# Attention and FP4 FFN block: the first attention unit's row maxima are taken during the FFN tiles, through a PSUM bank that the transposes leave idle

## Chip, cores and metric

One core of one Trainium2 chip runs the whole block. The metric is device microseconds of that core for one execution, as the median of several executions; lower is better.

## Reference

The input x is 2 x 2048 tokens of 256 features. The block adds two branches of the layer-normalised input to x:

```python
xn = layernorm(x)                                   # no affine
q, k, v = lora(xn, Wq..), lora(xn, Wk..), lora(xn, Wv..)   # 16 heads of 16
s = q @ k.T / sqrt(16) + slopes * (i - j) + causal_mask
attn = softmax(s) @ v @ Wp.T
fq = fp4_quant_dequant                              # blocks of 16, scale = max|.| / 6
h = silu(fq(xn) @ fq(w_gate).T) * (fq(xn) @ fq(w_up).T)    # 704 wide
out = x + attn + fq(h) @ fq(w_down).T
```

## The kernel before, in words

The program of each engine is written out by hand; engines meet through semaphores, and each engine runs its own instructions strictly in order. There are four stages.

**Preparation.** The weights are loaded, the LoRA products folded into the projections, and the FFN weights quantised and transposed.

**FFN tiles.** There are 32 tiles of 128 tokens, one software-pipelined step each (`tile_step` on PE, ACT, DVE and POOL, mostly inside hardware loops of two tiles). In step s PE runs, in this order: `turn_hq(s-2)` (six transposes of the quantised hidden tile into the PSUM banks `hid_a` and `hid_b`), `turn_xn(s+1)`, `gate(s)`, `down(s-2)`, `up(s)`, `turn_xq(s+1)` and `project_qkv(s+1)`. DVE adds the down product of tile s-2 to x (`add_ffn`, L1178), and then runs the eleven-step quantisation chain of the hidden tile s (`h_chain`, of which L1138 is step 1 and needs `up(s)`; L1157, L1159 and L1164 are steps 9 to 11), interleaved with that of x for tile s+2 (`x_chain`) and with the rest of q and k (L1173). Tiles 3 to 8 also carry three sums of the layer norm each (L1079). POOL takes three steps of the x chain and the low part of q and k (L487). ACT casts the high part of q and k (L932).

q and k are kept as three bf16 parts each, so that a bf16 product of 96 rows is as good as an f32 one. After each tile SP stores its three parts to a DRAM scratch (`store_parts`, L376, three DMAs). There are two buffers for the parts: L932 of tile s+2 waits until the store of tile s has landed. After tile 15, the last of the first batch element, SP issues `load_unit(0, 0)` between two of the stores: twelve DMAs of 256 KB (L384), each of which writes 16 partitions of `q_t` or `k_t` with 4 heads x 2048 tokens, that is 64 runs of 4 KB. `load_unit(0, 1)` follows when all tiles are stored.

**Attention.** There are eight units of one batch element and four heads; four groups of 512 queries each; in each group the steps run over blocks of 128 keys (40 steps in a unit). In a step PE computes the transposed scores of the next step (`scores`, L772, with the causal mask added in L775 on the diagonal), ACT takes their exponential (L1004), and PE weighs the values with it (L791). The softmax needs each row's maximum ahead of this. It comes from a separate product ("max" items, 160 in a unit, listed in `CHUNKS`): PE computes 128 queries x up to 512 keys (`max_scores`, L743), and DVE reduces them over the keys (L1244; on the diagonal L1250, with the mask). When a group of queries is complete, DVE takes the negated maximum (L1260), POOL splits it into three bf16 parts, PE transposes them ("neg" items, L751), DVE copies them (L1264) and SP loads them as three more rows of `q_t` (`load_neg`, L409, three DMAs). A group's scores wait for these rows (`neg_loaded`). Items go through a ring of three PSUM banks: PE waits until DVE has emptied the slot.

`unit_plan` spreads the items over the steps of a unit. A unit runs its own items from number 88 on, and then the first 88 of the next unit (`LEAD`). The first unit has no unit ahead of it. Its first 68 items (`FIRST_LEAD`) and two negs make up `LEAD_PLAN`, a loop of 70 items that runs between the FFN and the first scores. Inside it stand the last tile's `turn_hq`, its down product (ring items 10 to 15) and its `add_ffn` (after item 17). The first unit itself then runs 92 own items and the next unit's 88. At the start of every other unit SP issues `load_unit` of the unit after it, and any `load_neg` queues behind that.

**Output.** The projection with Wp, and eight stores.

Of the kernel before, what the change touches and what calls it, by code (L numbers as in the profile page):

```python
# [25 lines left out]
ds = bass.ds  # L26
# [53 lines left out]
FIRST_LEAD, LEAD = 68, 88  # L80
# [55 lines left out]
LEAD_PLAN = negs_after([("max", 0, q) for q in range(FIRST_LEAD)])  # L136
# [25 lines left out]
def block_kernel(nc, x, wq, aq, bq, wk, ak, bk, wv, av, bv, wp, w_gate, w_up, w_down, alibi, out):  # L162
# [3 lines left out]
    with ExitStack() as ctx:  # L166
# [68 lines left out]
        cursor[0] = 4 * qt_cols  # L235
# [13 lines left out]
        q_t = [take(qt_cols).bitcast(BF16).rearrange("p (h n) -> p h n", h=HPU) for _ in range(2)]  # L249
        k_t = [take(qt_cols).bitcast(BF16).rearrange("p (h n) -> p h n", h=HPU) for _ in range(2)]  # L250
        v_u = [take(TPB * HPU * VW).rearrange("p (t h d) -> p t h d", t=TPB, h=HPU) for _ in range(2)]
        probs = [take(HPU * GROUP).rearrange("p (h n) -> p h n", h=HPU) for _ in range(2)]
        o_t = sb("o_t", [P, GROUP])
# [15 lines left out]
        ones_in, pads_set = sem("ones_in"), sem("pads_set")  # L269
# [75 lines left out]
        def _(sp):  # L345
# [41 lines left out]
            with sp.Fori(0, TPB // 2) as k:  # L387
                for i in range(2):
                    store_parts(2 * k + i, i)

            for i in range(2):
                sp.wait_ge(qk_stored[i], 48 * (TPB // 2))
            for i in range(2):

                sp.dma_start(q_t[i][ROWS_S:ROWS_MAX], alibi[0:HPU, 3:6].rearrange("h c n -> c h n")).then_inc(ones_in, 16)
            load_unit(0, 0)
            with sp.Fori(TPB // 2, TILES // 2) as k:
                for i in range(2):
                    store_parts(2 * k + i, i)
            for i in range(2):  # L400
                sp.wait_ge(qk_stored[i], 48 * (TILES // 2))
            load_unit(0, 1)

            def load_neg(i, g, ring):

                sp.wait_ge(ring_taken, ring + 1)
                for part in range(3):
                    row = ROWS_MAX + part
                    sp.dma_start(q_t[i][row:row + 1, :, g * GROUP:(g + 1) * GROUP],  # L409
                                 neg_rows[part * HPU:(part + 1) * HPU, g, :]).then_inc(neg_loaded[g], 16)  # L410

            def unit(n, k, i, plan, load):
                if load:

                    sp.wait_ge(valued, n * NSTEP)
# [4 lines left out]

            for j, (kind, _, g) in enumerate(LEAD_PLAN):
                if kind == "neg":
                    load_neg(0, g, j)
            unit(0, 0, 0, PLAN_FIRST, False)
# [14 lines left out]
        def _(pool):  # L439
# [56 lines left out]
            tile_step(0, 0)  # L496
            quantise_weight(nc.gpsimd, "down", ON_POOL[-1])
            tile_step(1, 1)
            with pool.Fori(1, TILES // 2 - 1) as k:
                for i in range(2):  # L500
                    tile_step(2 * k + i, i)
            for i in range(2):
                low_of_qk(TILES - 2 + i, i)


            pool.wait_ge(ffn_added, TILES)
            pool.wait_ge(qk_stored[0], 48 * (TILES // 2))
            pool.wait_ge(qk_stored[1], 48 * (TILES // 2))
            for i in range(2):
                nc.gpsimd.memset(v_u[i][:, :, :, DH:VW], 1.0).then_inc(v_ones, 1)  # L510

# [21 lines left out]

            def unit(n, plan):
# [3 lines left out]

            for kind, _, what in LEAD_PLAN:
                if kind == "max" and what in GROUP_END:  # L540
                    split_neg(0, GROUP_END.index(what))
# [24 lines left out]
        def _(pe):  # L566
# [65 lines left out]
            def project_qkv(s):  # L632
# [7 lines left out]

                if not isinstance(s, int) or s >= 1:
                    pe.wait_ge(qk_rested, s)
# [45 lines left out]

# [670 lines left out]
```

## Time and profile before

| | |
|---|---|
| median of 3 runs | 1399.4 us (1395.36 to 1406.23) |
| the profiled execution's own time | 1394.05 us |
| its span, first to last instruction | 1392.3 us |
| mean granted TensorE clock | 0.961 of 2.4 GHz |
| busy in the span | PE 1318.2 us (95%), DVE 1122.1 (81%), ACT 816.5 (59%), POOL 224.3 (16%) |
| FFN tiles | about 43 to 422 us |
| lead of 70 items, first scores | 422.07 to 462.13 us |
| first attention unit | 462.13 to 581.61 us |
| second attention unit | 581.61 to 695.37 us |
| output | about 1340 to 1392 us |

All rows are of the one profiled execution. A busy share over the whole span mixes stages with different limits, so the rows further down are taken by stage. In rows of the timeline the columns are start and duration in us, engine, line, operation, tiles and count; a bracket gives the idle time of that engine just before, and what ended it. Rows of one engine overlap by their pipelining, so a piece's cost is the distance from one start to the next, not its duration.

### The profile page before, as it was taken

To read this page: it belongs to the slowest core of one execution; us is meant where nothing else is said; L and a number is where in the kernel's file an instruction comes from. 1 tells how busy PE (TensorE), PEld (TensorE's weight loads), DVE (VectorE), ACT (ScalarE), POOL (GpSimd) and SP (SyncE) were. 2 spreads that over 40 slices of the span, in tenths; PEclk is the share of its full clock that TensorE was granted. 3 is DMA by queue.
4 is the path that set the end of the run, shared out by engine and by line. 5 is a ranking of instruction groups with operands and counts; after the bars stand their busy time and mean duration, and the time that the engine had idled before them with its cause. 6 is when DMAs were issued, how large, how long until landed. Compare 5 with 4: busy or idle time off the path is not lost.

```text
span 1392.3 us, 28422 instructions
## 1 busy us (share of the span) xinstructions
PE 1318.2 (95%) x8036; PEld 658.7 (47%) x8036; DVE 1122.1 (81%) x2677; ACT 816.5 (59%) x1761; POOL 224.3 (16%) x314
## 2 busy tenths in 40 slices
PE   6799999799997999999999999999989999999998
PEld 4577777577773333333333333343333333334337
DVE  7979988588888899678978978988868887898603
ACT  2354555344441566766676666776657666666782
POOL 4634444244430000000000000000000000000002
PEclk7799999899996899999999999999999999999999
DMA  6011115511226000250070070061034007000003
GB/s 214 13 37 43 34 34 76 77 34 35 44 49 79 1 2 2 31 65 2 2 95 2 2 97 2 2 75 21 2 47 52 2 10 87 2 2 2 1 1 121
DMA packets 71595, 52.22 MB, mean 38 GB/s; under 512 B 53822, under 2 KB 64854, under 8 KB 71470
## 3 DMA queue, kind: packets, MB, share of 16 engines
q1 hardware_dynamic: 71470, 50.69, 22.1%
q8 instruction: 62, 1.02, 0.4%
q14 instruction: 63, 0.52, 0.2%
HBM read 33.51 MB, written 16.78 MB: 36 GB/s over the span
## 4 chain that ended last, share of the span: by engine, by line
PE 67%; issue 11%; DVE 9%; DMA 6%; POOL 4%; ACT 1%; SPq 0%; DVEq 0%; POOLq 0%; ACTq 0%
PE bank L791 17%; PE bank L743 17%; PE bank L772 14%; PE bank L652 5%; DMA arena<-neg_rows 4%; PE bank L681 3%; DVE chunk_max L1244 3%; PE bank L857 2%; POOL arena L487 2%; PE bank L645 2%; DVE bank L1250 2%; DMA qk_scratch<-arena 2%; PE bank L775 2%; PE bank L638 1%; PE bank L760 1%
## 5 line engine op out<-in xcount | busy, mean ns | idle before, releaser
L1004 ACT ACTIVATE arena<-bank 128x512 f32<-128x512 f32 (+3 forms) x1280 | 592.9, 543 | 303.3 <-PE bank L772 153.1
L1244 DVE TENSOR_REDUCE chunk_max<-bank 128x1 f32<-128x512 f32 x768 | 503.5, 685 | 63.6 <-PE bank L743 58.1
L743 PE MATMUL bank<-arena 99*128 99x512 bf16 (+3 forms) x1280 | 452.9, 362 | 12.3 <-DVE chunk_max L1250 7.6
L772 PE MATMUL bank<-arena 102*128 102x512 bf16 (+3 forms) x1280 | 413.1, 355 | 13.4 <-DMA arena<-neg_rows 9.2
L791 PE MATMUL bank<-arena 128*32 128x512 f32 (+3 forms) x2560 | 302.2, 544 | 1.6 <-ACT o_t L1014 1.4
L743 PEld LDWEIGHTS bank<-arena 99*128 99x128 bf16 x1280 | 122.2, 98 | 358.9 <-DVE chunk_max L1244 181.7
L1250 DVE CUSTOM_DVE_ANT_0 bank<-bank,mask_row 128x128 f32<-128x128 f32 (+3 forms) x512 | 249.2, 497 | 34.4 <-PE bank L743 30.7
L772 PEld LDWEIGHTS bank<-arena 102*128 102x128 bf16 x1280 | 125.6, 99 | 103.8 <-ACT arena L1004 33.9
L525 POOL CAST neg_parts<-neg_max 128x16 bf16<-128x16 f32 x32 | 8.2, 256 | 829.6 <-DVE neg_max L1260 829.6
L775 PE MATMUL bank<-mask_col,ident_b 128*128 128x128 bf16 x512 | 105.2, 221 | 2.8 <-issue 2.8
L681 PE MATMUL bank<-wd_t,arena 128*128 128x256 f32 x384 | 93.8, 394 | 9.3 <-ACT arena L953 9.3
L791 PEld LDWEIGHTS bank<-arena 128*32 128x32 f32 x2560 | 51.1, 108 | 80.1 <-ACT arena L1004 46.5
L681 PEld LDWEIGHTS bank<-wd_t,arena 128*128 128x128 f32 x384 | 74.6, 198 | 19.9 <-ACT arena L953 9.8
L652 PE MATMUL bank<-wu_t,arena 128*128 128x512 f32 (+1 forms) x256 | 81.2, 460 | 0.0
L652 PE MATMUL bank<-wg_t,arena 128*128 128x512 f32 (+1 forms) x256 | 81.0, 459 | 0.0
L1250 DVE DVE_READ_ACCUMULATOR2_ANT chunk_max<- 128x1 f32 x512 | 72.0, 141 | 0.0
L775 PEld LDWEIGHTS bank<-mask_col,ident_b 128*128 128x128 bf16 x512 | 50.9, 99 | 33.2 <-issue 3.2
L645 PEld LDWEIGHTS bank<-arena,wqk_t 128*128 128x128 f32 x512 | 64.6, 198 | 1.9
L925 ACT COPY arena<-bank 128x256 f32<-128x256 f32 x32 | 11.9, 372 | 90.1 <-PE bank L629 90.1
L645 PE MATMUL bank<-arena,wqk_t 128*128 128x128 f32 x512 | 64.5, 281 | 0.0
L1269 DVE RECIPROCAL rden<-bank 128x16 f32<-128x16 f32 x32 | 8.2, 257 | 69.5 <-PE bank L760 69.5
L652 PEld LDWEIGHTS bank<-wu_t,arena 128*128 128x128 f32 x256 | 47.1, 191 | 32.3 <-issue 30.7
(122 smaller groups left out, 1264.9 us busy)
## 6 DMA issues: line engine op xcount, KB each, us to landing
arena<-qk_scratch SPq DMA_DIRECT2D x96, 256.0 KB
qk_scratch<-arena SPq DMA_DIRECT2D x96, 128.0 KB, 2.0
out_dram<-x_all SPq DMA_DIRECT2D x8, 512.0 KB, 2.9
x_all<-in_L_attn_x_dram SPq DMA_DIRECT2D x1, 2304.0 KB, 14.6
x_all<-in_L_attn_x_dram SPq DMA_DIRECT2D x1, 1536.0 KB, 10.9
arena<-neg_rows SPq DMA_DIRECT2D x96, 4.0 KB
arena<-alibi_dram SPq DMA_DIRECT2D x8, 96.0 KB
arena<-in_L_ffn_w_down_dram SPq DMA_DIRECT2D x1, 704.0 KB, 12.1
```

The costliest lines, as they stand in the source:

```text
L487: nc.gpsimd.tensor_tensor(qk_part[i][:, 2].rearrange("p j n -> p (j n)"), qk_rest[i], qk_part[i][:, 1].rearrange("p j n -> p (j n)"), ALU. ...
L645: last = nc.tensor.matmul(qk_ps[:, j * P:(j + 1) * P], wqk_t[:, c, j * P:(j + 1) * P], xn_t[:, c, :], start=(c == 0), stop=(c == EC - 1))
L652: last = nc.tensor.matmul(ps[:, lo:hi], xq_t[:, c, :], w[:, c, lo:hi], start=(c == 0), stop=(c == EC - 1))
L681: last = nc.tensor.matmul(down_ps, hq_t[:, c, :], wd_t[:, c, :], start=(c == 0), stop=(c == HC - 1))
L743: nc.tensor.matmul(ring_ps[slot][:, 0:keys], q_t[i][0:ROWS_MAX, h, t * P:(t + 1) * P], k_t[i][0:ROWS_MAX, h, c * GROUP:c * GROUP + keys], ...
L772: last = nc.tensor.matmul(score_ps[h][:, off:GROUP], k_t[i][0:ROWS_EXP, h, kb * P:(kb + 1) * P], q_t[i][0:ROWS_EXP, h, g * GROUP + off:(g ...
L775: last = nc.tensor.matmul(score_ps[h][:, off:off + P], ident_b[:], mask_col[:], start=False, stop=True)
L791: last = nc.tensor.matmul(val_ps[h * VW:(h + 1) * VW, off:GROUP], v_u[i][:, kb, h, :], probs[step % 2][:, h, off:GROUP], start=kb == 0, st ...
L857: last = nc.tensor.matmul(bank[:, 4 + i, 0:E], o_in_t[i][:, c * P:(c + 1) * P], wp_t[:, c, :], start=(c == 0), stop=(c == EC - 1))
L1004: nc.scalar.activation(probs[step % 2][:, h, off:GROUP], score_ps[h][:, off:GROUP], ACT.Exp).then_inc(exped, 1)
L1244: V.tensor_reduce(dst, ring_ps[slot][:, 0:keys], AX.X, ALU.max).then_inc(ring_taken, 1)
L1250: V.tensor_tensor_reduce(ring_ps[slot][:, 0:keys], ring_ps[slot][:, 0:keys], mask_row[:, GROUP - keys:GROUP], 1.0, -3.0e38, ALU.add, ALU.m ...
```

## The change

- `FIRST_LEAD` becomes 88, as in other units: the first unit is left with items 88 to 159 of its own (and the next unit's 88). Of items 0 to 87, the first 68, and the negs of groups 0 and 1, become 70 "early" items, and 20 stay in the lead.
- The early items have 81 places: in each of the tile steps 5 to 31, after `gate` (1), after `down` (2) and after `up` (3). `early_plan` spreads the 70 evenly over them. PE writes them into `hid_a`, the bank of the transposes, which is idle between the copy of `hq` and the next `turn_hq`. It is one bank: each early item waits until DVE has taken the one before (`early_taken`), and for `hq_copied`; `turn_hq(s)` waits until the early items up to step s+1 are taken.
- DVE takes the item of place 1 before step 10 of the chain of the tile before, that of place 2 after `add_ffn`, that of place 3 before step 2.
- q and k of the first unit are loaded by groups of 512 tokens, after tiles 3, 7, 11 and 15: four times twelve DMAs of 64 KB (64 runs of 1 KB each) in place of twelve of 256 KB. After tile 3 two DMAs of constant rows (`ones_in`) come first. The negs of groups 0 and 1 are split on POOL and loaded by SP in the steps after they fall due.
- Unit 1's q and k are loaded after the last `add_ffn`, at the start of unit 0, as in other units; before, this was during the lead. The arena is laid out so that unit 0's `q_t` and `k_t` and both `v_u` are clear of the FFN's working tiles.
- The copies of the first unit's values and the memset of `v_u` move into the FFN stage. The tile loops of PE, ACT, DVE, POOL and SP are unrolled. DVE waits for the constants at its start, where it waited ahead of the lead.

```diff
-FIRST_LEAD, LEAD = 68, 88
+FIRST_LEAD, LEAD = 88, 88
+EARLY_CHUNKS, EARLY_FROM, EARLY_PLACES = 68, 5, (1, 2, 3)
...
-LEAD_PLAN = negs_after([("max", 0, q) for q in range(FIRST_LEAD)])
+LEAD_PLAN = negs_after([("max", 0, q) for q in range(EARLY_CHUNKS, FIRST_LEAD)])
+def early_plan():
+    items = negs_after([("max", 0, q) for q in range(EARLY_CHUNKS)])
+    places = [(s, p) for s in range(EARLY_FROM, TILES) for p in EARLY_PLACES]
...
+        s, p = places[j * len(places) // len(items)]
...
@@ sync
+            for s in range(TILES):
+                store_parts(s, s % 2)
+                if s < TPB and s % TPG == TPG - 1:
+                    for i in range(2):
+                        sp.wait_ge(qk_stored[i], 48 * (s + 1) // 2)
...
+                    load_first(s // TPG)
+                for (at, _), (j, kind, g) in EARLY.items():
+                    if kind == "neg" and at == s - 1:
+                        sp.wait_ge(early_taken, j + 1)
+                        load_neg_rows(0, g)
...
+            sp.wait_ge(ffn_added, TILES)
...
-            unit(0, 0, 0, PLAN_FIRST, False)
+            unit(0, 0, 0, PLAN_FIRST, True)
@@ tensor, turn_hq
+                taken = sum(at <= s + 1 for at, _ in EARLY)
+                if taken:
+                    pe.wait_ge(early_taken, taken)
@@ tensor
+            def early_item(s, p):
...
+                pe.wait_ge(hq_copied, s - 1)
+                if j >= 1:
+                    pe.wait_ge(early_taken, j)
...
+                    nc.tensor.matmul(early_ps[:, 0:keys], q_t[0][0:ROWS_MAX, h, t * P:(t + 1) * P],
+                                     k_t[0][0:ROWS_MAX, h, c * GROUP:c * GROUP + keys], start=True, stop=True).then_inc(early_filled, 1)
...
                 if this:
                     gate(s)
+                early_item(s, 1)
                 if before and after:
                     down(s - 2)
+                early_item(s, 2)
                 if this:
                     up(s)
+                early_item(s, 3)
@@ vector
+            EARLY_IN = {10: 1, 2: 3}
+
             def tile_step(s, i, before=True, this=True, after=(True, True)):
                 if before:
                     add_ffn(s - 2)
+                early_item(s, 2)
                 for step in range(1, CHAIN + 1):
+                    if step in EARLY_IN:
+                        early_item(s + 1 if step == 10 else s, EARLY_IN[step])
                     if this and step != FLOORED:
                         h_chain(s, step)
```

## Rows read from the trace of the kernel before

**Rows 1.** Windows: busy us of each engine, granted clock, DMA share, GB/s.

```profile
270.00:404.00 134.00, 134.00 (x706) 105.73 (x705) 115.50 (x230) 65.62 (x132) 58.78 (x48) 1.00 0.16 34
422.07:462.13 40.06, 33.76 (x92) 11.88 (x92) 35.60 (x111) 4.70 (x11) 3.78 (x10) 0.59 0.49 56
```

**Rows 2.** Timeline of one FFN tile, PE and DVE alone.

```profile
336.44 0.89 DVE L1138 TENSOR_TENSOR arena<-bank,arena 128x704 f32<-128x704 f32 x1 [1.40 <-PE bank L652]
...
339.01 0.82 PE L675 MATMUL bank<-ident,arena 128*128 128x128 f32 x6
...
343.29 1.30 DVE L1159 SCALAR_TENSOR_TENSOR arena<-arena 128x704 f32<-128x704 f32 x1
...
344.85 2.53 PE L652 MATMUL bank<-wu_t,arena 128*128 128x512 f32 x8
...
347.48 0.89 DVE L1138 TENSOR_TENSOR arena<-bank,arena 128x704 f32<-128x704 f32 x1 [1.34 <-PE bank L652]
```

**Rows 3.** DVE's groups by form, 270 to 404 us: busy, mean ns, idle before.

```profile
L1159 DVE SCALAR_TENSOR_TENSOR arena<-arena 128x704 f32<-128x704 f32 x12 | 15.6, 1301 | 0.4
...
L1138 DVE TENSOR_TENSOR arena<-bank,arena 128x704 f32<-128x704 f32 x13 | 11.6, 891 | 18.6 <-PE bank L652 18.6
```

**Rows 4.** Timeline, step 1 of the chain in a tile that carries sums.

```profile
103.62 0.89 DVE L1138 TENSOR_TENSOR arena<-bank,arena 128x704 f32<-128x704 f32 x1 [0.41 <-PE bank L652]
```

**Rows 5.** Timeline around the load of unit 0, and DMA in a window of it.

```profile
228.84 5.46 SPq L384 DMA_DIRECT2D arena<-qk_scratch  x12
...
247.50 0.89 DVE L1138 TENSOR_TENSOR arena<-bank,arena 128x704 f32<-128x704 f32 x1 [1.34 <-PE bank L652]
...
260.45 0.59 ACT L932 CAST arena<-bank 128x512 bf16<-128x512 f32 x1 [11.47 <-DMA qk_scratch<-arena]
...
270.04 0.89 DVE L1138 TENSOR_TENSOR arena<-bank,arena 128x704 f32<-128x704 f32 x1 [2.13 <-PE bank L652]
...
244.00:248.00 4.00, 4.00 (x18) 2.87 (x17) 2.63 (x4) 0.88 (x3) 2.84 (x2) 1.00 1.05 124
```

**Rows 6.** The page's DMA issues: KB each, us to landing.

```profile
x_all<-in_L_attn_x_dram SPq DMA_DIRECT2D x1, 2304.0 KB, 14.6
```

**Rows 7.** Timeline of the lead and of the first scores.

```profile
428.52 0.63 PE L743 MATMUL bank<-arena 99*128 99x512 bf16 x1
...
429.80 0.31 PE L743 MATMUL bank<-arena 99*128 99x128 bf16 x1
...
434.45 0.41 DVE L1178 TENSOR_TENSOR x_all<-x_all,bank 128x256 f32<-128x256 f32 x1
...
462.13 0.63 PE L772 MATMUL bank<-arena 102*128 102x512 bf16 x1
```

**Rows 8.** DVE's groups by form in the lead, 422 to 462 us.

```profile
L1244 DVE TENSOR_REDUCE chunk_max<-bank 128x1 f32<-128x512 f32 x29 | 19.4, 685 | 0.0
```

**Rows 9.** Timeline of ACT: steps 14 and 20 of unit 0, then of unit 1.

```profile
500.55 2.23 ACT L1004 ACTIVATE arena<-bank 128x512 f32<-128x512 f32 x4 [0.44 <-PE bank L772]
...
521.37 2.30 ACT L1004 ACTIVATE arena<-bank 128x512 f32<-128x512 f32 x4 [1.38 <-PE bank L775]
...
621.14 2.23 ACT L1004 ACTIVATE arena<-bank 128x512 f32<-128x512 f32 x4 [1.15 <-PE bank L772]
...
638.97 2.08 ACT L1004 ACTIVATE arena<-bank 128x512 f32<-128x512 f32 x4 [0.78 <-PE bank L775]
```

**Rows 10.** Timeline, a full max product and what PE starts next.

```profile
467.78 0.38 PE L743 MATMUL bank<-arena 99*128 99x512 bf16 x1
468.00 0.27 PE L772 MATMUL bank<-arena 102*128 102x256 bf16 x1
```

**Rows 11.** Timeline at the start of unit 1: its loads and the rows of group 2.

```profile
582.99 5.67 SPq L384 DMA_DIRECT2D arena<-qk_scratch  x12
...
597.98 1.83 SPq L409 DMA_DIRECT2D arena<-neg_rows  x3
...
613.39 1.89 PE L772 MATMUL bank<-arena 102*128 102x512 bf16 x4 [2.83 <-DMA arena<-neg_rows]
```

More of the change, by code:

```diff
@@ L135 @@
 PLAN_FIRST, PLAN, PLAN_LAST = unit_plan(0), unit_plan(1), unit_plan(UNITS - 1)
-LEAD_PLAN = negs_after([("max", 0, q) for q in range(FIRST_LEAD)])
+LEAD_PLAN = negs_after([("max", 0, q) for q in range(EARLY_CHUNKS, FIRST_LEAD)])
+def early_plan():
+    items = negs_after([("max", 0, q) for q in range(EARLY_CHUNKS)])
+    places = [(s, p) for s in range(EARLY_FROM, TILES) for p in EARLY_PLACES]
+    out = {}
+    for j, (kind, _, what) in enumerate(items):
+        s, p = places[j * len(places) // len(items)]
+        group = CHUNKS[what][0] // TPG if kind == "max" else what
+        assert s >= TPG * (group + 1) + 1, (j, s)
+        out[s, p] = (j, kind, what)
+    assert len(out) == len(items)
+    return out
+EARLY = early_plan()
+EARLY_ITEMS = len(EARLY)
 A_TAIL = 10
@@ L385, in load_unit, with load_first, load_neg_rows @@
                 sp.dma_start(k_t[i][ROWS_S:ROWS_EXP], alibi[ds(k * HPU, HPU)].rearrange("h c n -> c h n")).then_inc(qk_loaded[i], 16)
[L387 to L406, printed above, removed]
+            def load_first(g):
+                for w, (tile, split) in enumerate(((q_t[0], SPLIT_Q), (k_t[0], SPLIT_K))):
+                    for r, part in enumerate(split):
+                        src = qk_scratch[part, w, 0:HPU * DH, g * GROUP:(g + 1) * GROUP]
+                        sp.dma_start(tile[r * DH:(r + 1) * DH, :, g * GROUP:(g + 1) * GROUP],
+                                     src.rearrange("(h d) n -> d h n", d=DH)).then_inc(first_loaded[g] if g < GROUPS - 1 else qk_loaded[0], 16)
+            def load_neg_rows(i, g):
                 for part in range(3):
@@ L493, in tile_step @@
                     x_chain(s + 2, i, step)
[L496 to L510, printed above, removed]
             def carry_wait(n):
@@ L532, in split_neg, with early_negs @@
                     ins.then_inc(neg_step, 1)
+            def early_negs(s):
+                for (at, _), (_, kind, what) in EARLY.items():
+                    if kind == "max" and what in GROUP_END and at == s - 1:
+                        split_neg(0, GROUP_END.index(what))
+            for s in range(TILES):
+                if s < TILES - 2:
+                    tile_step(s, s % 2)
+                else:
+                    low_of_qk(s, s % 2)
+                if s == 0:
+                    quantise_weight(nc.gpsimd, "down", ON_POOL[-1])
+                if s == 3:
+                    pool.wait_ge(wd_turned, HC)
+                    for i in range(2):
+                        nc.gpsimd.memset(v_u[i][:, :, :, DH:VW], 1.0).then_inc(v_ones, 1)
+                early_negs(s)
             def unit(n, plan):
@@ L720, in _ @@
             pe.wait_ge(wd_copied, HC)
-            tile_step(2, 0)
-            with pe.Fori(1, TILES // 2 - 1) as k:
-                tile_step(2 * k + 1, 1)
-                tile_step(2 * k + 2, 0)
+            for s in range(2, TILES - 1):
+                tile_step(s, s % 2)
             tile_step(TILES - 1, 1, after=False)
@@ L821, in _ @@
             pe.wait_ge(qk_rested, TILES)
-            for ring, (kind, _, what) in enumerate(LEAD_PLAN):
+            for ring, (_, _, what) in enumerate(LEAD_PLAN):
                 if ring == RING:
@@ L1030, in unit @@
                     if following and 2 <= step < 2 + GROUPS:
[L1032 removed]
+                        if not isinstance(n, int):
+                            act.wait_ge(valued, n * NSTEP)
                         values(k + 1 if i else k, 1 - i, step - 2)
[L1036 to L1042 removed]
+            act.wait_ge(v_copied, TILES)
+            unit(0, 0, 0, PLAN_FIRST, None, True)
             with act.Fori(0, UNITS // 2 - 1) as k:
```

185 lines of the change are left out of this document (104 added, 81 removed).

## The prediction

> **What bounds the kernel now.** I read the stages first, by windows. In the FFN tiles PE is busy 134.00 of 134.00 us at full clock, DVE 115.50 [rows 1]. The timeline of one tile says what that means: a tile lasts 11.04 us (336.44 to 347.48), and DVE ends each round by waiting 1.34 to 1.40 us for `up` [rows 2]. So PE sets the pace, and DVE has 18.6 us over 13 tiles to spare, 1.43 us a tile [rows 3]; in tiles 3 to 8, which carry the sums, only 0.41 [rows 4]. The lead is the opposite: of 40.06 us DVE works 35.60 and PE runs at a clock of 0.59 [rows 1], that is mostly at 1.2 GHz; ACT has nearly nothing to do. In unit 0 both PE and DVE are nearly full. Last I looked for holes in the FFN and found one: the load of unit 0 is issued at 228.84 in front of a store, ACT then waits 11.47 us for that store at 260.45, and step 1 of the chain comes 22.54 us after the one before (247.50 to 270.04) where a tile takes 11.04: 11.5 us lost [rows 5].
>
> **The change, part by part.** All sums are against the profiled execution's own 1394.05 us; the median of the runs shown is 1399.4, 5.35 above it, and I carry the difference over to that median.
>
> *Lead, removed.* The first score stands at 462.13 [rows 7]. What it cannot pass is the last `add_ffn`, which ended at 434.45 + 0.41 = 434.9. It stands behind 18 lead items. They were the small ones of groups 0 and 1 (5760 columns of keys) and become those of group 2 (8320). The 2560 more columns are 3.4 us at 685 ns for 512 [rows 8] if DVE alone set the pace there. But items 10 to 15 alternate with the down product, 1.28 us apart (428.52 to 429.80 [rows 7]), which is PE's pace and does not grow as much. Between 0 and 3.4 I take 1.5: first score at 436.5, gain 25.6 us (23.8 to 27.2). The other work of the lead (values on ACT, memset on POOL) goes into FFN tiles where both engines are half idle: 65.62 and 58.78 of 134 us [rows 1]. It costs nothing there; uncovered it would be at most the 4.70 and 3.78 us that they work in the lead [rows 1].
>
> *Unit 0, 20 items fewer.* From step 14 to step 20 unit 0 takes 20.82 us, unit 1 takes 17.83 us [rows 9]. By the plan the first has 36 items there and the second 28, so an item costs (20.82 - 17.83) / 8 = 0.37 us. 20 items: 7.5 us. Bounds: 20 x 0.2 = 4 if only PE's 0.22 us for 512 columns counts [rows 10], 12 if DVE's durations of up to 685 ns do [rows 8].
>
> *The load's hole, removed.* 11.5 us, if the four loads that replace it make none. SP has the time: twelve issues took 5.46 us [rows 5], and the next store comes a tile later. The data have the time if they go by bytes: 3.1 MB kept the queue at 124 GB/s [rows 5], so a quarter is 6.3 us. The old load and the store behind it took 228.84 to 260.45, 31.6 us, and the wait was 11.5 of these, so a load that is over in about 20 us is free. The shorter runs (1 KB, were 4 KB) are the unknown: x came in 1 KB runs, 2304 of them in 14.6 us [rows 6], by which 768 runs take 4.9 us. I take no stall. Queued behind SP's new waits (stores landed, `early_taken`) is only the next store. The first early item comes about one and a half tiles, 17 us, after the store of tile 3 is issued, and its data need about 12: 5.46 of issues and 6.3 of transfer.
>
> The Trainium skill, "DMA: Bandwidth & Descriptors", section "Measured (HBM→SBUF, 128 partitions, SWDGE, issued from GpSimd)", speaks against this part: it wants DMAs of 1 MiB and calls those under 64 KB dominated by their descriptors, and the change goes from 256 KB to 64 KB. By the fit under "Anatomy of one DMA" on that page, about 2.0 us and the bytes at 436 GB/s for each, twelve one after the other would take an estimated 26 us, over the 20 that are free, and by it the sum below would lose some 23 us. The rows of the old load show twelve DMAs in flight together, so I do not take it into the sum.
>
> *Early items on PE, added.* 68 products with 27,264 columns and 8 transposes of 128. A full product lets the next start after 0.22 us (467.78 to 468.00 [rows 10]); by columns that is 28,288 / 512 x 0.22 = 12.2 us. No row shows the seam between a bf16 product and an f32 one; each may expose some weight load. Below, nothing; above, the cold 0.63 us of a full product [rows 7], 0.4 x 70 = 28 more. The FFN runs at full clock, so I take 2 us: 14 us on a PE that is always busy, 0.52 us a tile over 27 tiles.
>
> *Early items on DVE, added.* The lead is nearly the same 70 items: 35.60 less two `add_ffn` of 0.41 is 34.8 us [rows 1, 7], 1.29 us a tile against 1.43 to spare. So DVE hides them, barely, and PE stays the bound. In tiles 5 to 8 there are 11 items, small ones, at about 0.4 us: 1.1 us a tile against 0.41, so DVE runs 0.7 over the old tile and 0.4 to 0.5 over PE's new one; 2 us in all. FFN stage: 16 us.
>
> *The single bank, waits added.* Behind a waiting early item on PE stands the whole tile. The tightest place is the second: PE writes it when it reaches `up`, at 344.85 in the old tile, some 0.4 us later in the new. It needs place 1 taken, which DVE does just before step 10: 343.29, and 0.65 us later for place 3, and 0.65 for the item itself, 344.6 [rows 2]. PE comes at 345.2: 0.6 us to spare, no wait. `turn_hq` needs place 3 taken, about 1.6 us after step 1 starts, and comes 2.6 us after it (339.01 [rows 2]), a little later in the new tile: no wait.
>
> DVE's steps 9 to 11 are drawn out where POOL works (1301 ns for step 10, 891 for step 1, equally wide [rows 3]), and place 1 falls just there. If the early item is held likewise, that is 0.41 us a tile more on DVE, and it is DVE that sets the pace. A rule bears on this: the Trainium skill, "SBUF — State Buffer", section "Who interferes with whom", says a VectorE instruction with at most one SBUF input does not contend with GpSimd. An early item reads PSUM and at most the mask; by the rule it is not held, and the sum stays. No row here shows such an item beside POOL's work.
>
> *Unit 1's load, moved into unit 0.* It now lies ahead of the negs of group 2, as in unit 1, where these landed 30.4 us after the load's issue (582.99 to 613.39) and held PE 2.83 us [rows 11]. Unit 0 reached step 14 38 us after its first score [rows 7, 9], step 12 at about 33. 0 to 3 us; I take 0.5. Unrolled loops: PE lost nothing to its loops (134.00 of 134.00 [rows 1]), so 0.
>
> **Sum:** -25.6 - 7.5 - 11.5 + 16 + 0.5 = -28 us: 1366 for a profiled execution, 1371 against the median.
>
> **Rivals.**
> *DVE becomes the bound.* For: it has 0.14 us a tile left by my sum. If each of 2.6 items costs its 0.7 us and a gap of 0.1, and POOL adds 0.41, a tile is 11.04 - 1.43 + 2.1 + 0.4 = 12.1 us: 29 us for the stage, net -15, 1384. Against: the lead's measured total.
> *Cheaper than thought.* Only the columns count (12) and unit 0 gives back DVE's 12 us: -37, 1362.
> *Slower: each group load takes as long as the whole one,* because it has the same 768 runs. Place: the stores behind it after tiles 3, 7, 11 and 15. Price: 11.5 us each, 46; net +18, 1417. It decides from a load of 20 us on; at 26 us each the change loses nearly everything. Against: rows 6.
> *PE waits in every tile and its clock falls,* as in the lead, where it waited and had 0.59 [rows 1]. From a tile of 11.04 + 44/27 = 12.7 us on the change loses; at a clock of 0.87 the 11.56 us become 13.3, 61 us: net +17, 1416. Against: 0.6 us of margin at place 2.
> *It doesn't do what it says:* the first scores do not come earlier, since the values, the rows of group 0 or the loads are late. Then only the hole and unit 0 remain: -19 + 16, 1396. Against: all of these are due tiles ahead.
>
> **How the numbers follow.** Forecast (1363 to 1380): 0.60. Cheaper: 0.13. DVE bound: 0.13. Loads: 0.06; clock: 0.04; late scores: 0.04. About 1% either way (14 us) is what a measurement of this kernel can tell. Faster by more: forecast, cheaper and half of the DVE case, less a little for what I have not seen: 0.76. Within 1%: the rest of the DVE case, late scores and some of what I have not seen: 0.15. Slower: most of the loads and the clock: 0.09. The range takes in the cheaper case and the DVE case with PE's dearer seams: 1353 to 1395.
>
> **What would show it.** Step 1 of the chain should come every 11.5 to 11.7 us in tiles 9 to 30, with PE busy throughout and DVE still waiting 0.1 to 0.4 us for `up`; no wait of ACT's L932 on a store; the first score under 2 us after the last `add_ffn` (was 27); unit 0 near 112 us (was 119.5). I am wrong if PE idles in the tiles, if tiles 4, 8, 12 and 16 have holes, or if step 12 of unit 0 waits long for its rows.

## The result and the profile after

The changed kernel takes 1361.0 us (median of 4 executions, 1360.6 to 1363.0) against 1398.7 before (1395.4 to 1406.2): ratio 0.973, 95% interval 0.970 to 0.976, 37.7 us less. The profiled executions stand at 1361.15 and 1394.05, 32.9 apart. The rest of the 37.7 is the place of the profiled execution among its fellows: before's lay 4.7 us under its median, after's 0.1 over.

Five points of the timelines cut the two spans into stages (starts, us; the last copy of `o_t` ends the units):

| stage | before | after | difference | forecast |
|---|---|---|---|---|
| up to step 1 of the chain in tile 5 | 114.65 | 115.23 | +0.6 | 0 |
| from there to step 1 in tile 31 | 299.29 | 303.13 | +3.8 | +4.5 |
| lead: to the first score | 48.19 | 21.05 | -27.1 | -25.6 |
| unit 0: to the last copy of `o_t` | 121.40 | 115.27 | -6.1 | -7.0 |
| units 1 to 7 | 768.62 | 764.58 | -4.0 | 0 |
| output | 40.15 | 40.14 | 0.0 | 0 |

The windows of the changed kernel: two rows that answer to [rows 1], then unit 0 and unit 1 (busy us of PE, weight loads, DVE, ACT, POOL; granted clock; DMA share; GB/s):

```profile
270.00:404.00 134.00, 134.00 (x695) 103.05 (x694) 120.32 (x261) 64.02 (x130) 60.28 (x52) 1.00 0.15 33
423.00:439.40 16.40, 11.51 (x40) 6.10 (x37) 13.88 (x30) 1.33 (x3) 0.00 (x0) 0.79 0.00 1
439.41:552.10 112.69, 110.09 (x724) 38.36 (x724) 93.34 (x241) 77.80 (x168) 4.03 (x16) 0.98 0.24 31
552.10:665.40 113.30, 108.60 (x742) 40.46 (x735) 92.41 (x236) 76.54 (x169) 4.04 (x16) 0.98 0.25 31
```

PE is still busy throughout these tiles. The timeline of the tile that stands in [rows 2], in the changed kernel, PE and DVE:

```profile
335.29 0.89 DVE L1198 TENSOR_TENSOR arena<-bank,arena 128x704 f32<-128x704 f32 x1 [1.38 <-PE bank L691]
...
341.99 0.68 DVE L1244 TENSOR_REDUCE chunk_max<-bank 128x1 f32<-128x512 f32 x1
342.59 0.87 DVE L1219 SCALAR_TENSOR_TENSOR arena<-arena 128x704 f32<-128x704 f32 x1
...
343.98 0.38 PE L746 MATMUL bank<-arena 99*128 99x512 bf16 x1
344.20 2.53 PE L691 MATMUL bank<-wu_t,arena 128*128 128x512 f32 x8
...
344.95 0.68 DVE L1244 TENSOR_REDUCE chunk_max<-bank 128x1 f32<-128x512 f32 x1
...
346.87 0.89 DVE L1198 TENSOR_TENSOR arena<-bank,arena 128x704 f32<-128x704 f32 x1 [1.24 <-PE bank L691]
```

The tile takes 11.58 us instead of 11.04. An early product on PE lets the next matmul start 0.22 us later (343.98 to 344.20). DVE still ends the round by waiting 1.24 us for `up` (L691), hardly less than in [rows 2], though it took two 0.68 us maxima. One reason is the tile itself, 0.54 us longer on PE, which gives DVE as much more time. Its groups by form, 270 to 404 us, show another:

```profile
L1244 DVE TENSOR_REDUCE chunk_max<-bank 128x1 f32<-128x512 f32 x18 | 12.2, 678 | 0.0
L1219 DVE SCALAR_TENSOR_TENSOR arena<-arena 128x704 f32<-128x704 f32 x12 | 11.7, 973 | 0.1
L1198 DVE TENSOR_TENSOR arena<-bank,arena 128x704 f32<-128x704 f32 x11 | 9.8, 891 | 12.3 <-PE bank L691 12.3
```

Step 10 of the chain (L1219) fell from 1301 ns [rows 3] to 973.

The load's hole: the four group loads on SP's queue, and two of ACT's high parts at the place where it waited 11.47 us for a store [rows 5]; the wait is now on PE's products:

```profile
96.05 5.81 SPq L419 DMA_DIRECT2D arena<-qk_scratch  x12
...
233.44 7.03 SPq L419 DMA_DIRECT2D arena<-qk_scratch  x12
...
245.92 0.59 ACT L1000 CAST arena<-bank 128x512 bf16<-128x512 f32 x1 [1.47 <-PE bank L684]
257.43 0.59 ACT L1000 CAST arena<-bank 128x512 bf16<-128x512 f32 x1 [1.47 <-PE bank L684]
```

The end of the lead, which answers to [rows 7], with ACT:

```profile
438.94 0.41 DVE L1238 TENSOR_TENSOR x_all<-x_all,bank 128x256 f32<-128x256 f32 x1
439.41 0.39 PE L843 MATMUL bank<-arena 102*128 102x512 bf16 x1 [0.53 <-DVE x_all L1238]
439.94 1.28 ACT L1075 ACT_TABLE_LOAD   x1 [11.36 <-PE bank L846]
...
441.88 0.34 PE L843 MATMUL bank<-arena 102*128 102x384 bf16 x1 [1.20 <-ACT arena L1075]
```

The first score follows the last `add_ffn` by 0.06 us. The load of Exp's table, which the old lead had covered, now stands behind that score and costs PE a wait of 1.20 us.

### The profile page after: what moved, and what is told of

The parts are those of the page before. It is cut to its first block, busy times and chain, and to the rows that moved or that the text cites. A ratio compares the mean times of both kernels' runs of the same rounds, so it can differ in the third digit from the quotient of the medians.

```text
span 1359.4 us, 27297 instructions
## 1 busy us (share of the span) xinstructions
PE 1299.2 (96%) x8036; PEld 657.4 (48%) x8036; DVE 1106.9 (81%) x2677; ACT 813.8 (60%) x1761; POOL 226.9 (17%) x314
## 4 chain that ended last, share of the span: by engine, by line
PE 82%; DVE 8%; DMA 4%; issue 3%; ACT 2%; POOL 1%; SPq 0%; DVEq 0%; ACTq 0%; POOLq 0%
PE bank L862 18%; PE bank L814 17%; PE bank L843 15%; PE bank L691 10%; PE bank L723 6%; DMA arena<-neg_rows 4%; PE bank L684 4%; PE bank L925 2%; PE bank L676 2%; DVE chunk_max L1244 2%; PE bank L846 2%; PE bank L717 1%; ACT arena L1075 1%; DVE bank L1249 1%; PE bank L831 1%
## 5 line engine op out<-in xcount | busy, mean ns | idle before, releaser
L814 PE MATMUL bank<-arena 99*128 99x512 bf16 (+3 forms) x1212 | 424.7, 355 | 8.8 <-DVE chunk_max L1249 5.7
L814 PEld LDWEIGHTS bank<-arena 99*128 99x128 bf16 x1212 | 115.7, 97 | 330.8 <-DVE chunk_max L1244 161.8
L691 PE MATMUL bank<-wu_t,arena 128*128 128x512 f32 (+1 forms) x256 | 81.2, 460 | 0.0
L691 PE MATMUL bank<-wg_t,arena 128*128 128x512 f32 (+1 forms) x256 | 81.0, 459 | 0.0
L723 PEld LDWEIGHTS bank<-wd_t,arena 128*128 128x128 f32 x384 | 73.2, 193 | 12.6 <-ACT arena L1021 1.2
L691 PEld LDWEIGHTS bank<-wu_t,arena 128*128 128x128 f32 x256 | 46.2, 190 | 34.0 <-issue 30.7
```

Source lines behind the costliest of these rows:

```text
L691: last = nc.tensor.matmul(ps[:, lo:hi], xq_t[:, c, :], w[:, c, lo:hi], start=(c == 0), stop=(c == EC - 1))
L723: last = nc.tensor.matmul(down_ps, hq_t[:, c, :], wd_t[:, c, :], start=(c == 0), stop=(c == HC - 1))
L814: nc.tensor.matmul(ring_ps[slot][:, 0:keys], q_t[i][0:ROWS_MAX, h, t * P:(t + 1) * P], k_t[i][0:ROWS_MAX, h, c * GROUP:c * GROUP + keys], ...
```

## The experiments

**The loads alone.**

```diff
- load_unit(0, 0)                          # after the stores of tile 15
+ load_first(s // TPG)                     # after those of tiles 3, 7, 11, 15
```

> The kernel before with one part of the change alone: SP loads unit 0's first operands in four groups of 512 tokens (48 transfers of 64 KB) behind the stores of tiles 3, 7, 11 and 15, where it was one load of twelve 256 KB transfers behind tile 15; SP's tile loop is unrolled for it. No early items, the lead as it was. My theory (a transfer of a quarter of the bytes is over before the next store needs the queue): the wait of 11.5 us of ACT on that store goes and nothing comes for it, 1387 us, ratio 0.992. Rival, each group load takes as long as the whole since it has as many runs: four holes instead of one, 1.025 or about 1433 us. Rival, the hole was due to something else in tile 18 (the hand-over of the LayerNorm's last part, for instance): it stays, ratio 1.000.

Measured 1386.5 against 1394.6 (ratio 0.9935, 0.991 to 0.996). The stage of the tiles takes 287.84 us instead of 299.29, 11.45 less: the hole and nothing but the hole. (The medians lie 8.1 us apart, 5.6 to 12.6 by the interval, which holds the 11.45.) ACT's line by itself, 85 to 300 us, waits for PE alone:

```profile
L939 ACT CAST arena<-bank x20: 586/586/587, 85.1 to 295.4; 128x512 bf16<-128x512 f32 x20
its engine sat idle before it (us, times) until:
  PE bank L650: 27.9, 20
```

With this kernel as the base, what the early items add to the tiles is 303.13 - 287.84 = 15.3 us; I had 16. A second kernel with the same tiles (the changed one with its units' loop unrolled, below) takes 303.09 there, so single executions can be compared by this stage.

**Small transfers, but not spread.**

```diff
- load_unit(0, 0)
+ for g in range(GROUPS):                  # all after tile 15
+     load_first(g)
```

> The kernel before with the same 48 transfers of 64 KB as in the run by groups, but all of them behind the store of tile 15, as the one load was. It tells the size of a transfer from its place. My theory (bytes queued ahead of the store count, not the size of a transfer): ACT waits on that store again, 11 us or, as SP now has 48 issues of 0.45 us to make (22 us) where it had twelve (5.5 us), up to 25 us; step 1 of the chain has one hole of 11 to 28 us, ratio 1.000 to 1.012. Rival (short transfers let the store through by themselves): no wait of ACT on the store, ratio 0.992 as by groups. Rival (short transfers are inefficient, each costs its 2 us): 48 of them one after the other 96 us, hole over 70 us, ratio 1.05.

One execution, 1391.4 us. SP's queue and ACT:

```profile
230.09 23.12 SPq L392 DMA_DIRECT2D arena<-qk_scratch  x48
253.26 10.30 SPq L377 DMA_DIRECT2D qk_scratch<-arena  x9
...
257.88 0.59 ACT L940 CAST arena<-bank 128x512 bf16<-128x512 f32 x1 [7.77 <-DMA qk_scratch<-arena]
```

The hole is back, so it is the place that makes it, not the size. It is smaller than with the one load: 6.5 us by step 1 of the chain against 11.5, and 7.77 by ACT's wait against 11.47, where I had expected 11 to 28. From the first issue to ACT's start it takes 27.8 us, of which 20.0 are free; with the one load 31.6 less 11.5 [rows 5], 20.1. That is the 20 us from which I had said a load costs. The 48 transfers take 0.48 us each to issue, and the store behind them has landed 4.7 us after the last: they overlap, they aren't served one by one.

**Who pays for the items.** Three kernels take the cost of one engine away or double it.

```diff
 take_max_of:  + if filled is early_filled: keys = P          (DVE, 128 columns)
 early_item:   + keys = P                                     (PE, 128 columns)
 early_item:   + nc.tensor.matmul(early_ps[:, 0:keys], ...)   (PE, twice)
```

> The changed kernel, with VectorE taking only the first 128 columns of each early product's maximum (it leaves out the rest of those maxima); PE computes all columns as before. The early items on DVE fall from about 0.68 to 0.3 us. My theory (PE sets the tile's time, DVE's work is hidden): step 1 of the chain still comes every 11.5 to 11.6 us in tiles 9 to 30, DVE waits 0.5 to 0.8 us longer for the up product, time within 3 us of 1361. If step 10 of the chain got shorter in the changed kernel because an early item that is not held by POOL stands before it, a shorter early item gives part of that back: step 10 between 0.97 and 1.3 us in the mean. Rival (DVE is the bound in part): the tile falls toward 11.04 us, 10 us or more faster, near 1350.

> The changed kernel with every early product computed for its first 128 columns of keys only (the maxima over the rest read stale data: part of the maxima is left out); DVE takes maxima of full width as before. 18560 columns fewer on PE. My theory (columns cost 0.22 us per 512): 8.0 us less in the tiles, 0.30 us a tile, step 1 every 11.3 us, DVE's wait for up 0.3 us shorter, time 1353. Rival (seams): the tile stays within 0.1 us of 11.6 us, time 1359 to 1361. Rival (DVE bound): no change of the tile and no wait of DVE for up left.

> The changed kernel with every early product issued twice on PE into the same bank (the second writes the same values); DVE's work unchanged. My theory (PE sets the tile's time and an early product costs its columns, 0.22 us for 512): 27264 more columns are 11.7 us more, step 1 of the chain 0.43 us a tile later, tiles 9 to 30 at 12.0 instead of 11.6 us, DVE's wait for up 0.4 us longer, time 1373 (1370 to 1376). Rival (what costs is the seam between the bf16 products and the f32 work, not the columns: two alike products share one seam): under 4 us more. Rival (DVE is the bound): nothing more.

Times of one execution each: 1364.3, 1357.8 and 1381.4 us, each outside what I had expected. Their units scatter (below; with doubled products units 1 to 7 took 9.1 us more than in the changed kernel), so I read the tiles. From step 1 of tile 5 to that of tile 31: 302.26 (DVE 128), 298.39 (PE 128) and 314.57 (twice) against 303.13. Doubling the products adds 11.4 us, by columns I had 11.7: PE pays. Between tiles 27 and 28 lie three full products; step 1 there in the changed kernel, with 128 columns, and twice:

```profile
370.24 0.89 DVE L1198 TENSOR_TENSOR arena<-bank,arena 128x704 f32<-128x704 f32 x1 [0.86 <-PE bank L691]
381.97 0.89 DVE L1198 TENSOR_TENSOR arena<-bank,arena 128x704 f32<-128x704 f32 x1 [0.94 <-PE bank L691]
```

```profile
366.91 0.89 DVE L1199 TENSOR_TENSOR arena<-bank,arena 128x704 f32<-128x704 f32 x1 [0.65 <-PE bank L691]
378.27 0.89 DVE L1199 TENSOR_TENSOR arena<-bank,arena 128x704 f32<-128x704 f32 x1 [0.56 <-PE bank L691]
```

```profile
378.39 0.89 DVE L1200 TENSOR_TENSOR arena<-bank,arena 128x704 f32<-128x704 f32 x1 [1.23 <-PE bank L691]
390.77 0.89 DVE L1200 TENSOR_TENSOR arena<-bank,arena 128x704 f32<-128x704 f32 x1 [1.58 <-PE bank L691]
```

The tile takes 11.73, 11.36 and 12.38 us; it took 11.09 before. So three full products add 0.64, 0.21 each, and three more right behind them 0.65, 0.22 each: at full width the seam costs nothing and the columns count. Three products of 128 columns add 0.27, 0.09 each, where 128 columns would be 0.055: a short bf16 product between f32 work leaves some 0.035 us exposed. With this, 128 columns should give some 4.4 us in tiles 12 to 29, and gave 4.2. The rest of the 8.0 did not come: tiles 5 to 11 and the last one, where PE does not set the pace alone, gave 0.55 us, for 2.0 by columns. With DVE's maxima cut, tiles 16 to 29 kept their times within 0.01 us: DVE is hidden there. Its groups by form, in the kernel with DVE's 128 columns:

```profile
L1219 DVE SCALAR_TENSOR_TENSOR arena<-arena 128x704 f32<-128x704 f32 x12 | 14.7, 1225 | 0.1
L1198 DVE TENSOR_TENSOR arena<-bank,arena 128x704 f32<-128x704 f32 x11 | 9.8, 892 | 18.4 <-PE bank L691 18.4
```

Step 10 is drawn out again, 1225 ns. In the tile of [rows 2] it ends 8.15 us after step 1 in before, 8.17 in the changed kernel and 8.11 here, with no item ahead of it, a full one and a short one. By these rows a full item ahead of step 10 isn't held and only takes up time by which step 10 would be longer, so the item of place 1 is nearly free to DVE; that it is POOL's work that holds step 10 is argued from [rows 3], and no run takes POOL away.

Behind tile 16 only the last step, tile 30 to 31, fell, from 13.31 to 12.48 us; it was 11.09 before. There `down` of tile 29 stands behind `up`, so places 1 and 2 follow each other with nothing between, and PE waits for the single bank; `add_ffn` comes late, and the item of place 2 stands behind it, ahead of step 1, where nothing hides it. The changed kernel, PE, then DVE:

```profile
412.05 0.38 PE L746 MATMUL bank<-arena 99*128 99x512 bf16 x1 [0.91 <-DVE chunk_max L1244]
```

```profile
417.42 0.42 DVE L1238 TENSOR_TENSOR x_all<-x_all,bank 128x256 f32<-128x256 f32 x1 [3.44 <-PE bank L723]
417.76 0.68 DVE L1244 TENSOR_REDUCE chunk_max<-bank 128x1 f32<-128x512 f32 x1
418.36 0.88 DVE L1198 TENSOR_TENSOR arena<-bank,arena 128x704 f32<-128x704 f32 x1
```

The wait (0.91), the item (0.60 from start to start) and the columns of three products (0.54 at 0.22 us for 512) are 2.05 of the 2.2 us.

**One item at two places.**

```diff
- EARLY_CHUNKS, EARLY_FROM, EARLY_PLACES = 68, 5, (1, 2, 3)
+ EARLY_CHUNKS, EARLY_FROM, EARLY_PLACES = 58, 5, (1, 2, 3)
```

> The changed kernel with 58 chunks early instead of 68, so that the lead has 30 products instead of 20; unit 0 and all else unchanged. It prices one item at both places. My theory: 10 full products leave the tiles (10 x 0.22 = 2.2 us less there) and 10 come into the lead, at DVE's 0.685 us each (6.9 us): 4.7 us slower than the changed kernel, 1366, the first score 6.9 us later after step 1 of tile 31. Rival (the lead's time goes by the chain of tile 31 to its add_ffn, the products lie beside it): the lead grows by under 3 us, time within 1 us of 1361.

One execution, 1362.2 us. The lead grew from 21.05 to 25.95 us, 0.49 us an item: between PE's 0.22 and DVE's 0.685, presumably since part of them lies beside the chain of tile 31. The tiles gave back 0.3 us, not 2.2: the other spacing put products of 384 and 512 columns into DVE's round of tile 9, right behind LayerNorm's variances, where there had been 128 and 256; PE waits 1.67 us for the single bank at 161.49, and step 1 of tile 10 alone came 1.35 us later. My 4.7 fails on that, the rival on the lead: 1362.2 is near its time, but by units 1 to 7, which took 2.7 us less than in the changed kernel.

**The loops.** Unrolled: the tile loops of the kernel before; the units' loop of the changed one; the units' loop of the kernel before; both loops of the kernel before.

```diff
- with pe.Fori(1, TILES // 2 - 1) as k:    # and ACT, DVE, POOL
+ for s in range(2, TILES - 1):
```

```diff
- with pe.Fori(0, UNITS // 2 - 1) as k:    # and SP, POOL, ACT, DVE
+ for k in range(UNITS // 2 - 1):
```

> The kernel before with only the FFN's tile loops unrolled on PE, ACT, DVE and POOL; every instruction and wait is the same. My theory: PE was busy without a break over the tiles, so the loops cost nothing, ratio 1.000 (1396 to 1401 us), and the 4 us that the changed kernel gained in units 1 to 6 do not come from here. Rival, the branches of the tile loops did cost: up to 2.5 us for each of 14 turns if PE's were exposed as in the units' loop, ratio 0.975. Second rival: shorter loops elsewhere shift what the engines hold of their programs, and the units' loop gains the 4 us, ratio 0.997.

> The changed kernel with the loop over units 1 to 6 unrolled on every engine: no branch back, all else the same. My theory, from the two idle spells of PE that no wait of the kernel explains (2.46 us at 777.75 and 2.64 us at 1000.24 in the changed kernel, right after the two turns of that loop) and from the run with unrolled tile loops, where four such spells of 2.5 to 5.5 us take 15.6 us: a turn makes the engine fetch its program anew; without turns both spells go, 5 us less, 1356, ratio to before 0.969 against 0.973. Rival (the program is fetched late wherever it is long, branch or none): the spells stay or more come, 1361 or slower. Second rival (the idle spells are hidden by later slack, the transfers of the neg rows end last): 1361.

> The kernel before with only the loop over units 1 to 6 unrolled on every engine. It tells how much of the change's gain is a matter of where that loop lies in the program. My theory (each turn of the loop costs PE one or two fetches of 2.4 to 5.5 us, in whichever kernel): 7 to 11 us less, ratio 0.993; the change, with the loop unrolled on both sides (the changed kernel with it unrolled took 1350.9), is then worth 34 to 38 us. Rival (the kernel before had no such loss, only the changed one): ratio 1.000.

> The kernel before with the FFN's tile loops and the loop over the units unrolled. The tile loops unrolled alone were 12 us slower. My theory (the tile loops cost nothing; unrolling them only moved the units' loop to a place in the program where each turn needs two fetches): the same as with the units unrolled alone, ratio 0.993. Rival (the longer straight program of the tiles has a cost of its own): 8 to 12 us above that, ratio 1.001.

| kernel | us | ratio to before, 95% |
|---|---|---|
| before, tile loops unrolled | 1406.7 | 1.009 (1.006 to 1.012) |
| changed, units' loop unrolled | 1350.9 | 0.968 (0.966 to 0.970) |
| before, units' loop unrolled | 1386.1 | 0.9925 (0.990 to 0.995) |
| before, both unrolled | 1383.0 | 0.991 (0.988 to 0.994) |

My 1.000 for the first was wrong, and not for the tiles: from tile 5 to 31 they take 298.83 us against 299.29. Units 3 and 5, into which the units' loop turns, took 118.41 and 118.50 us; in before 109.49 and 112.63. The turn into unit 3 of that kernel, ACT, then PE:

```profile
806.29 2.06 ACT L993 ACTIVATE arena<-bank 128x512 f32<-128x512 f32 x4 [2.48 <-PE bank L772]
...
812.94 0.42 PE L757 MATMUL bank<-ident,o_t 128*128 128x128 f32 x1
818.36 0.80 PE L757 MATMUL bank<-ident,o_t 128*128 128x128 f32 x3 [5.00 <-issue]
```

ACT starts its first Exp 1.6 us after PE wrote the scores for it (by PE's timeline at 804.45 + 0.22), and PE stops for 5.00 us between the first and second of four like transposes, which wait for nothing. A third stop, on PE at every turn, shows in the rows of the loop's own line. In the changed kernel this is L904 on PE's queue (count, then duration in ns: least, median and most):

```profile
L904 PEldq COMPARE_BRANCH  x3: 83/3618/3665, 778.5 to 1225.4; - x3
```

This is the branch at the end of the loop's body: 83 ns where the loop ends, at 1225.4, and 3.67 and 3.62 us at the two turns. At the first it lasts from 778.54 to 782.21. PE, which had matmuls in its queue, idles 2.08 us up to 782.40, and at the second turn 2.02 us up to 1004.84. The profile puts these two waits down to Exp, but what PE computes next needs the first head's Exp alone, and that had ended at 780.93. In all nine kernels with the loop the branch takes 3.4 to 5.4 us at a turn, and PE goes on 0.2 us after its end, having idled 1.8 to 3.8 us. ACT idles behind its own branch, 2.46 us at 777.75 and 2.64 at 1000.24; these two spells, which I had put on PE when I unrolled the loop, are ACT's, and PE's stand beside them.

After the first turn PE's clock is 0.66 in 4.0 us and 0.92 in the 4.0 after that, after the second 0.58 and 0.99. By these rows the turns cost 2.08 + 0.34 x 4.0 + 0.08 x 4.0 = 3.8 and 2.02 + 0.42 x 4.0 + 0.01 x 4.0 = 3.7 us, an estimate of 7.5; unrolling took 10.1, where I had 5, and some 2.6 us stay unaccounted for.

PE's other stop, 4 to 6 us behind the end of its branch, does not come at every turn. The changed kernel has none; the one with doubled products, only 68 matmuls longer ahead of that loop, has one at both turns (3.56 us at 796.77, then 2.76), and before has one at its second turn (2.80 us up to 1042.07) and none at its first. So what a turn costs differs between programs that have the same loop, and in before from one turn to the next. Unrolling both loops in before is no slower than the units' alone, so the longer straight program costs nothing.

The Trainium skill, "Runtime: NRT & Kernel Launch", section "Instruction fetch mechanics", says that the program is prefetched in sequence, and that a taken branch to a page outside of the two at hand stalls until that page is fetched. The traces agree for PE's branch (3.4 to 5.4 us where it is taken, 0.08 where it is not), though no run shows the fetch itself, nor that PE's other stop is one.

With the units' loop unrolled on both sides, the change is worth 1386.1 - 1350.9 = 35.2 us.

**A version that beats both.** On the changed kernel with units unrolled:

```diff
+ nc.scalar.activation(std[:, 0:1], std[:, 0:1], ACT.Exp)     # ACT, behind its last FFN work
- EARLY_CHUNKS ... = 68        - A_TAIL = 10
+ EARLY_CHUNKS ... = 77        + A_TAIL = 6                   # in tile 31 place 1 alone
```

> The changed kernel with three things more: the units' loop unrolled; one Exp on one column of a dead buffer behind ACT's last FFN work, so that its table is there before the first scores; and 77 chunks early instead of 68 (no product at places 2 and 3 of tile 31, where PE waited for the bank), so that the lead has 11 products, with the down product of tile 31 from item 6 on. My theory: against the changed kernel with units unrolled (1350.9) the table gives 1.2 us, the lead 9 x 0.49 = 4.4 (the price of an item there from the run with ten more in it), tile 31 1 us, and nine more products in the tiles take 9 x 0.22 = 2.0: 1346. Rival (tiles 5 to 9, where DVE also has the LayerNorm's sums, can't take three items a tile): 2 to 4 us lost there, 1349. Rival (the lead ends with the chain of tile 31, not with the items): the lead shrinks by under 2 us, 1350.

and with SP's load of the next unit split:

```diff
- load_unit(...)                           # q and k: 12 transfers
+ load_unit(..., 0)                        # q: 6
  load_neg(...)                            # rows of -max of group 2
+ load_unit(..., 1)                        # k: 6
```

> The kernel with the three additions (units unrolled, table early, 77 early chunks), and SP's load of the next unit split: the six transfers of q, then the rows of -max of group 2, then the six of k, so that the rows no longer stand behind twelve transfers. In the kernels so far PE waits 2.1 to 4.6 us in each unit for these rows. My theory: unit 0 to 6 lose that wait, 7 x 2.3 = 16 us, 1330. Rival (another chain is late next: the masks' maxima on DVE): half of it, 1338. Rival that ends slower: the second half of the load comes so late that the first products of the next unit wait for it, over 2.3 us a unit, above 1350.

The first took 1349.4 us (ratio 0.966, 0.962 to 0.971), 1.5 less than without its two additions, which its four executions (1345.3 to 1352.0) do not set apart from nothing. The lead fell to 16.2 us and the table was loaded ahead, at 432.02, but the tiles rose by 3.5 us: tiles 12 to 29 by 2.0, as I had it, and tiles 5 to 11 by 3.3, as the rival had it, while the last one fell by 1.8. In tile 9 alone PE waits 1.84 us for the single bank.

The second took 1329.1 us (ratio 0.953, 0.949 to 0.957). My 1330 came near it by two errors that cancel: I started from 1346 and took 16 us off, where the split took 20.3 off 1349.4. (The 4.6 us of my expectation were ACT's idle time; PE's waits for these rows are 1.3 to 3.5 us, and unit 0 has none.) In it the rows go out at 453.75, between the halves, and no PE wait for them is left; in the first PE waited for them in each of units 1 to 6, as in [rows 11]. The split kernel on SP's queue, and the kernel without the split on PE, unit 1:

```profile
438.50 2.66 SPq L414 DMA_DIRECT2D arena<-qk_scratch  x6
453.75 1.82 SPq L429 DMA_DIRECT2D arena<-neg_rows  x3
455.61 2.78 SPq L414 DMA_DIRECT2D arena<-qk_scratch  x6
```

```profile
580.53 1.04 PE L844 MATMUL bank<-arena 102*128 102x512 bf16 x4 [1.83 <-DMA arena<-neg_rows]
```

A unit now takes 107.32 us, each of units 1 to 6 within 0.02 of that, where it took 108.5 to 118.5 in every other kernel. That is 3.8 us less than the mean without the split, for a wait of 1.8 to 3.0 us. The windows of the changed kernel, right before its wait in unit 1 and from its end on, show one reason in the third column from the end, the granted clock:

```profile
575.00:581.70 6.70, 6.70 (x59) 3.03 (x57) 6.16 (x13) 3.86 (x12) 0.00 (x0) 1.00 0.94 111
585.20:589.00 3.80, 3.80 (x17) 1.30 (x18) 1.05 (x2) 3.14 (x6) 0.00 (x0) 0.56 0.00 0
589.00:593.00 4.00, 4.00 (x25) 1.53 (x22) 3.53 (x9) 2.77 (x6) 0.00 (x0) 0.99 0.00 0
```

After 3.48 us of waiting the granted clock is 0.56 for the next 3.8 us, mostly at 1.2 GHz. This bears on the 4.0 us of units 1 to 7 in the first table. With the loop, these units took 767.4 to 770.9 us in three kernels with before's body and 761.9 to 767.7 in four with the changed one; with the loop unrolled 754.3 and 761.0 with before's and 755.8 and 758.5 with the changed one, in no order. The two kernels in which PE's other stop comes at both turns lie above all of these, 773.7 us with the doubled products and 781.7 with before's tile loops unrolled. The work of these units is the same on both sides, and a difference of 4.0 us lies within what the loop and the waits for the rows do from one kernel to the next; no run sets these two apart, so I give none of it to the items that moved.

## Why the prediction held, and where it didn't

- *Lead, 25.6:* measured 27.1. I had charged 1.5 us for the larger items; they cost nothing visible. What I did not see is the table of Exp, 1.2 us, exposed once the lead no longer covered it (it was loaded at 437.47 in before); it lies in unit 0's account.
- *Unit 0, 7.5 (near 112 us):* from ACT's first Exp at 441.23 to that of unit 1 at 552.76 it is 111.5 us. Its load and the rows of group 2, for which I took 0.5, cost no visible wait.
- *The load's hole, 11.5:* 11.45 by the run with the loads alone. The rule against it, some 2.0 us for each DMA (the Trainium skill, "DMA: Bandwidth & Descriptors", "Anatomy of one DMA"), is stated there for DMAs that GpSimd issues. In SP's queue, 48 behind each other, issued 0.48 us apart and over 4.7 us after the last issue, overlap, so that it does not add up here.
- *Early items on PE, 14, and tiles 5 to 8, 2:* 15.3 in all, but not in these parts, so that part of the agreement is luck. Tiles 12 to 29 took 9.6 us, where 0.52 a tile gives 9.4: full products have no seam, short ones have one. Tiles 5 to 11 took 3.5, where 0.52 a tile and the 2 give 5.6.
- *The single bank, no wait:* the step that failed. PE waits 0.91 us for it at 412.05 (and 0.23 at 149.94), and the last tile took 2.2 us more, where I had 0.5. My two margins were worked out in a tile that has `down` between places 1 and 2. With more items (the version that beats both) or others (58 early), the waits come in tile 9 too, 1.84 and 1.67 us; in before DVE already had no wait for `up` left in tiles 9 and 11, and I had looked at tiles 3 to 8 alone.
- *Early items on DVE:* hidden, as said, but the step that gave 0.1 to 0.4 us of wait left for `up` was mis-sized: 1.1 us are left (12.3 over 11). I had set the lead's 1.29 us a tile against the 1.43 of the old tile and left out the 0.52 by which my own sum lengthens it: 0.66. And I had left the rest of the chain as it was; step 10 gave 0.33 us back, which makes 0.99. The rule that I cited (the Trainium skill, "SBUF — State Buffer", "Who interferes with whom") agrees: the full maximum takes 678 ns beside POOL's work and 685 in the lead [rows 8].
- *The median:* I carried before's 5.35 us between profile and median over to the changed kernel, without a reason. Its executions lie within 2.4 us of each other and the profiled one at their middle, so my sum gives 1366 there and not 1371. Of the 5 us left, 4.0 lie in units 1 to 7, for which I had nothing.
- *Unrolled loops, 0:* so it is for the tile loops in the tiles; but the units' loop behind them, which I had not looked at, took 12 us more when they were unrolled in before.

The step of the chain came every 11.55 us in the mean from tile 9 to 30, inside the forecast's 11.5 to 11.7, single tiles at 10.6 to 12.0. The rival "cheaper" named 1362, near the time that came, but not how: the items cost 15.3 us, not 12, and unit 0 gave back 6.1 to 7.2, not 12. Loads, clock and late scores did not occur, and with these 70 items the DVE rival was further off than I thought.

**Still open:** why PE stops a second time behind some turns of the units' loop, in before behind one of two, and what the 2.6 us are that unrolling gave beyond the rows. Only the shift was tried, not each place.

## What to carry to other kernels

Work from a stage in which the bounding engine waits at a low clock can go into a stage in which that engine is saturated, if its price there is small: here 0.22 us an item against some 0.5 in the lead. That price holds while the buffer and the second engine have room: with all places filled, ten more items made tiles 5 to 29 longer by 5.3 us. Price the second engine with its neighbours, not alone, and check each buffer margin in the first and last round of the loop, whose order differs. Before a small difference is put down to an edit, look at the stages it didn't touch: here the turns of another loop took 12 us when the tile loops were unrolled, small transfers queued behind a large one 20.

## What the runs showed that I had not expected

- PE's branch back at a turn of the units' loop took 3.4 to 5.4 us (0.08 where the loop ends) and idled PE for 1.8 to 3.8; in some programs PE stopped for 2.8 to 5.5 more. Unrolling was worth 10 us. The profile put the first of these waits down to another engine.
- Three 4 KB transfers issued behind a 3 MB load held PE in units 1 to 6; between the halves of that load they held nothing, worth 20 us of 1349.
- Step 10 took 1301, 1225 or 973 ns in the mean by what DVE did ahead of it, and ended at nearly the same time in the tile.
